# Stores of a context key job placed behind the row of a unit two further on

### Which function is being tuned?

```python
for i in range(NL):                                  # NL = 6, B = 4, H = 16, HD = 8
    xn = _adaln(x, noise_emb, n1_w[i], n1_b[i])
    q, k, v = jnp.split(xn @ qkv_w[i].T, 3, axis=-1)
    q = _rope(q.reshape(B, L, H, HD)); k = _rope(k.reshape(B, L, H, HD))
    x = x + _attn(q, k, v, src_mask).reshape(B, L, D) @ so_w[i].T
    xn = _adaln(x, noise_emb, n2_w[i], n2_b[i])
    q = _rope((xn @ cq_w[i].T).reshape(B, L, H, HD))
    k = _rope((context @ ck_w[i].T).reshape(B, LC, H, HD))     # the context keys
    v = (context @ cv_w[i].T).reshape(B, LC, H, HD)
    x = x + _attn(q, k, v, ctx_mask).reshape(B, L, D) @ co_w[i].T
    xn = _adaln(x, noise_emb, n3_w[i], n3_b[i])
    h = jax.nn.gelu(xn @ f1_w[i].T + f1_b[i], approximate=False)
    x = x + (h @ f2_w[i].T + f2_b[i])
```

### What does the change do?

SyncE's store of context key job i stands behind the row and the loads issued at unit i + 4 instead of unit i + 2. The stores of the last four jobs, instead of the last two, follow the loop over the units. Nothing else differs.

```diff
                     rows(u)
                     if u + LOADS_AHEAD < UNITS:
                         load(u + LOADS_AHEAD)
-                    if 0 <= u - 2 < len(later):
-                        store(NJ + u - 2)
-                for i in range(max(0, UNITS - 2), len(later)):
+                    if 0 <= u - 4 < len(later):
+                        store(NJ + u - 4)
+                for i in range(max(0, UNITS - 4), len(later)):
                     store(NJ + i)
                 for i in range(JB):
                     wait(sp, parts_out[i], written(i, len(jobs)))
```

### What did one profiled run look like?

The page is one execution under the profiler, slowest core; times in us unless marked ns, Lnnn a source line. Parts: engine busy times, 40 slices in busy tenths (PEclk is TensorE's granted clock), DMA queues, the critical chain, the costliest instruction groups (busy, mean ns, idle before and its releaser), DMA issues. The chain is left out here.

```text
span 4657.3 us, 87581 instructions
## 1 busy us (share of the span) xinstructions
PE 3724.9 (80%) x33692; PEld 1724.4 (37%) x33692; DVE 3016.8 (65%) x6165; ACT 2510.2 (54%) x3319; POOL 824.3 (18%) x832
## 2 busy tenths in 40 slices
PE   5999999957777886688866887768866888668879
PEld 2555555534533223332333223332233323232236
DVE  4666666653356984489655994579844895559931
ACT  3555555534244783457633774447823676337733
POOL 2434343320131002400032001310023000320000
PEclk9999999978877997889977998889977999779979
DMA  2000000012122212322122221222123121222201
GB/s 55 5 10 5 10 5 1 1 51 85 37 77 55 49 38 64 74 46 45 33 78 65 45 52 40 73 57 46 36 67 79 37 52 26 83 61 49 48 20 32
DMA packets 208528, 208.57 MB, mean 45 GB/s; under 512 B 29438, under 2 KB 179034, under 8 KB 206938
## 3 DMA queue, kind: packets, MB, share of 16 engines
q1 hardware_dynamic: 208090, 202.69, 18.3%
HBM read 137.55 MB, written 64.18 MB: 43 GB/s over the span
## 5 line engine op out<-in xcount | busy, mean ns | idle before, releaser
L1330 ACT ACTIVATE probs<-psum 128x1024 f32<-128x1024 f32 x1472 | 1496.7, 1025 | 633.7 <-PE psum L1189 616.1
L1351 DVE TENSOR_REDUCE mp<-psum 128x1 f32<-128x400 f32 (+1 forms) x3072 | 1601.7, 569 | 159.1 <-PE psum L1159 150.2
L1202 PE MATMUL psum<-probs,v_ctx 128*9 128x256 f32 (+1 forms) x9984 | 776.8, 384 | 0.0
L1159 PE MATMUL psum<-kst,qst 57*128 57x400 bf16 (+1 forms) x3072 | 534.5, 344 | 283.2 <-DVE mp L1351 212.3
L1189 PE MATMUL psum<-qst,kst 57*128 57x256 bf16 (+1 forms) x5888 | 596.4, 282 | 18.5 <-DMA qst<-srow 17.5
L839 DVE TENSOR_REDUCE mp<-psum 128x2 f32<-128x928 f32 (+1 forms) x256 | 287.3, 1122 | 305.1 <-PE psum L658 304.4
L328 POOL TENSOR_SCALAR rstd<-mv 128x2 f32<-128x2 f32 x84 | 19.1, 228 | 2323.9 <-DVE mv L353 2323.9
L1189 PEld LDWEIGHTS psum<-qst,kst 57*128 57x128 bf16 (+1 forms) x5888 | 180.4, 97 | 646.2 <-issue 549.2
L1364 DVE TENSOR_REDUCE nm<-psum 128x2 bf16<-128x512 f32 x448 | 288.8, 692 | 183.6 <-PE psum L1166 175.3
L787 ACT ACTIVATE probs<-psum 128x1024 f32<-128x1024 f32 (+1 forms) x256 | 248.1, 970 | 162.4 <-PE psum L684 156.3
L953 POOL TENSOR_TENSOR psumm<-psumm,probs 128x512 f32<-128x512 f32 x192 | 259.7, 1353 | 405.8 <-ACT probs L787 391.8
(11 more groups left out here) (203 smaller groups left out, 4807.3 us busy)
## 6 DMA issues: line engine op xcount, KB each, us to landing
kst<-k_ctx_parts SPq DMA_DIRECT2D x192, 200.1 KB
kst<-k_ctx_parts SPq DMA_DIRECT2D x192, 100.1 KB
qst<-q_parts SPq DMA_DIRECT2D x224, 56.0 KB
kst<-k_self_parts SPq DMA_DIRECT2D x192, 56.0 KB
qst<-q_ctx_parts SPq DMA_DIRECT2D x192, 56.0 KB
kst<-k_ctx_parts SPq DMA_DIRECT2D x192, 50.0 KB
l_moe_w<-in_L_w SPq DMA_DIRECT2D x32, 256.0 KB, 2.8
W<-in_layers SPq DMA_DIRECT2D x7, 1155.0 KB
```

Source lines behind the costliest of these rows:

```text
L1159: mm = pe.matmul(psum[:, bank(n + hh), 0:cut[c + 1] - cut[c]], qst[rows, r, j, qt * P:(qt + 1) * P], kst[rows, r, j, cut[c]:cut[c + 1]], s ...
L1202: mm = pe.matmul(psum[VW * c:VW * c + VC, AB, 0:S], v[0:n, b, t, 4 * quad + c, :], probs[0:n, m % NP, (2 * hh + j) * S:(2 * hh + j + 1) * ...
L1330: act.activation(probs[0:n, s % NP, :], psum[0:n, slot(("step", s)):slot(("step", s)) + 2, :].rearrange("p a n -> p (a n)"), ACT.Exp, scal ...
L1351: dve.tensor_reduce(mp[:, u % 2, 2 * j + qt, hh, c:c + 1], psum[:, bank(n + hh), 0:cut[c + 1] - cut[c]], op=ALU.max, axis=AX.X).then_inc(m ...
```

### What were the times without the change?

| | before |
|---|---|
| time, median of 3 (us) | 4657.65 (4656.03 to 4658.59) |
| profiled execution: time, span (us) | 4659.06, 4657.3 |
| TensorE matmul busy | 3724.9 us (80%) |
| VectorE busy | 3016.8 us (65%) |
| ScalarE busy | 2510.2 us (54%) |
| GpSimd busy | 824.3 us (18%) |
| mean granted TensorE clock | 0.902 |
| chain of waits: last matmuls | PE 3% |

### Faster or slower?

New time over old: 0.9671, so faster.

| | before | after |
|---|---|---|
| time, median of four (us) | 4656.84 (4653.53 to 4658.59) | 4503.26 (4501.94 to 4504.74) |
| ratio, 95% interval | | 0.9671 (0.9654 to 0.9688) |
| span of the profiled execution (us) | 4657.3 | 4500.2 |
| TensorE matmul busy (us) | 3724.9 | 3648.1 |
| rest of the span, without a matmul (us) | 932.4 | 852.1 |

The kernel became 153.6 us faster. The span fell by 157.1 us: 76.8 us because the same 33692 matmuls took less time, 80.3 us because TensorE was less often without one.

What follows compares the result with a forecast made beforehand. It took SyncE's in-order queue, blocked by unfinished stores, to hold up TensorE, with queue issues and VectorE's maxima limiting next. Gain 126 + 31 - 15 = 142 us gives 4515 us, range 4450 to 4580.

Steps and rivals of the forecast that it cites:

- A row held behind an unfinished store: SyncE's queue, self attention: a row ready at 1342.64 us starts at 1348.28, held 5.6 us behind the last part's store.
- Both waits vanish: TensorE, self attention: waits for load-ending zeros (13.0 us a layer) and for the row (8.0 us) should nearly vanish.
- 126 us for the waits: Self attention of six layers: TensorE's waits for zeros and row, 21.0 us a layer, would be saved.
- 31 us for the matmuls at the lower clock: Products after a wait for zeros, 1.90 us against 1.05: six stretches a layer at 0.85 us would give back 31 us.
- 15 us given back to new waits: Subtracted from the expected gain for new waits, with queue issues and VectorE's maxima named as the next limits.
- 5.9 us a unit: Self attention unit, 7.4 us before, would fall by 1.5 us to 5.9, above the queue's 4.7 us.
- The 142 us: Total predicted gain, 126 + 31 - 15 us, spread as 142/96 = 1.5 us a unit.
- Both limits that the prediction named: Next limits per unit: SyncE's nine issues, about 4.7 us at 0.52 each, and TensorE's wait for VectorE's maxima.
- The way to a slower kernel: ScalarE's high part waits 2 us a unit for a store to free one of three buffers: 4693 us; slower 0.03.

### Why was the prediction right, and which of its terms were off?

**The main cause.** Before the change the queue of SyncE stood still at the store of a job whose parts had not been written, and the row of a unit and the loads of the unit three further on stood behind it. One such stand in the first layer's self attention, with the queue's issues (SPq), ScalarE (ACT) and GpSimd (POOL):

```profile
1334.30 0.59 ACT L1283 ACTIVATE srow<-psum 65x512 bf16<-65x512 f32 x1 [0.85 <-PE psum L1175]
...
1335.74 0.58 SPq L1108 DMA_DIRECT2D k_ctx_parts<-hi_layers  x1
...
1340.72 0.54 ACT L1294 ACTIVATE mid_layers<-rest_layers 128x401 bf16<-128x401 f32 x1
...
1341.29 0.57 SPq L1108 DMA_DIRECT2D k_ctx_parts<-mid_layers  x1
1341.34 0.96 POOL L1433 TENSOR_TENSOR lo_layers<-rest_layers,mid_layers 128x401 bf16<-128x401 f32 x1 [0.56 <-ACT mid_layers L1294]
...
1342.32 0.52 SPq L1108 DMA_DIRECT2D k_ctx_parts<-lo_layers  x1
...
1342.88 0.52 SPq L1100 DMA_DIRECT2D qst<-srow  x1
```

The queue stood 4.97 us, from 1336.32 to 1341.29, for the middle part, which ScalarE finished at 1341.26, and then 0.46 us for the last part. The row behind them had been ready since 1334.89. What the queue waited for at the stores, over the launch, before and then after:

```profile
SPq L1108 <- ACT mid_layers L1294: 202.1, 85, 5.2
SPq L1108 <- POOL lo_layers L1433: 47.1, 94, 1.4
```

```profile
SPq L1108 <- POOL lo_layers L1433: 39.9, 66, 1.4
SPq L1108 <- ACT mid_layers L1294: 23.4, 47, 2.1
```

So it was above all ScalarE's middle part that held the queue, 202.1 us against 23.4 after, and not the last part from GpSimd, 47.1 against 39.9. Behind such a stand TensorE waited for the loads, ran much of the next stretch at half its clock, and lost time twice. With the stores two units later the queue found its data ready or nearly so, and the time fell from 4656.84 to 4503.26 us. That it was the block, and not a share of gain for each unit of distance, is shown by a kernel with the stores only one unit later, which took 4505.06 us. The Trainium skill, "DMA: Bandwidth & Descriptors", section "Anatomy of one DMA", says of the GpSimd path that a semaphore wait is done by the issuing sequencer ahead of dispatch; the trace agrees for SyncE's, which stood up to 5.2 us at one store.

**A row held behind an unfinished store: right, but not by the part named.** The prediction read that the row ready at 1342.64 us was held 5.6 us by the store of a last part right ahead of it. In those 5.6 us the queue stood only 0.12 us for that part: the rest went to the row of the unit before, its loads and the store's other parts, all late from the stand shown above.

**Both waits vanish: right.** The prediction said that the waits for the ends of loads and for rows would nearly vanish. Over the launch, the weight loads' waits for loads in this stage's line fell from 159.1 to 85.4 us, those for rows from 50.2 to 0.2. Of the 85.4 us that stay, 74.0 are one wait of 12.2 to 12.4 us at the start of each of the six stages, before the first store of a job; the other three, 11.4 us in all, lie ahead of the six layers.

**126 us for the waits: too much.** It added six layers of all the wait that the trace put down to a transfer, 21.0 us each. Those were waits of the weight loads, which go ahead of the matmuls, so part of such a wait lies under matmuls that are still running. The trace of the kernel before has the matmuls' own waits too, 1300 to 1450 us:

```profile
PE psum L1166 <- DMA qst<-zeros: 11.3, 5, 2.6
...
PE psum L1189 <- DMA qst<-srow: 2.2, 5, 0.9
```

These are 13.5 us a layer, 81 us in six, and the time that TensorE was without a matmul fell by 80.3 us. Over the launch the weight loads' waits fell by 123.7 us, about what had been added up, but the matmuls' own waits for the same transfers only by 82.3: from 148.4 to 83.6 us for loads and from 17.5 us to none for rows. One wait for a row shows the difference:

```profile
1343.53 0.83 PE L1235 MATMUL psum<-ctxT,W 128*128 128x400 f32 x2
...
1344.51 0.11 PEld L1189 LDWEIGHTS psum<-qst,kst 57*128 57x128 bf16 x4 [0.79 <-DMA qst<-srow]
1344.52 0.39 PE L1189 MATMUL psum<-qst,kst 57*128 57x256 bf16 x4
```

The weight load waited 0.79 us, but the matmul before it ended at 1344.36, so TensorE was without a matmul for 0.16 us.

**31 us for the matmuls at the lower clock: too little.** It counted the products of probabilities and values alone, 0.85 us in six stretches a layer, and named the jobs' matmuls only as perhaps some more. The whole stretch runs slower: at a granted clock of 0.50 in 6.2 us behind one wait, against 1.00 in a steady unit after the change. Matmuls of all kinds took 76.8 us less, 26.5 us of it in the self attention's products (145.0 to 118.5) and 27.9 us in the two matmuls of the jobs (112.6 + 93.7 to 94.5 + 83.9). The Trainium skill, "TensorE: Matmul & The Clock Gate", Part 1, lists two clock states, 1.2 and 2.4 GHz; the 0.50 and 1.00 of these stretches agree.

**Loads rather than rows.** The prediction took the two waits as terms of one kind, by their length. They are not: with the loads alone freed, by running them one unit further ahead, the kernel took 4533.13 us, 82% of the gain, though the weight loads' waits for rows grew to 75.2 us; the matmuls' own waits for rows there were 20.7 us. With the rows alone freed, issued by ScalarE, it took 4615.18 us, 28%, with ScalarE's cost of issuing them in it.

**What the clock goes with.** With the loads alone freed the matmuls were 67.9 us shorter than before, so most of the lower clock went with the long waits for loads, five of 2.2 to 2.8 us in the first layer. But it is not the load that matters: with the stores four units later the waits for loads and rows were as short as after the change, and the products still took 1.90 us behind 3.86 us of other idle time of TensorE. Nor did each long wait bring it: with the rows alone freed, one wait of 2.15 us for a load in the first layer was followed by 3.4 us at a granted clock of 1.00, and the matmuls were 27.0 us shorter in all, though the waits for loads came to 161.6 us. What decides it was not tried by itself.

**15 us given back to new waits, 5.9 us a unit: off, in part by the division.** A steady unit takes 5.20 us. The 142 us had been spread over all 96 units, but the first units of each stage gain nothing and the last ones little. Both limits that the prediction named are near after the change: the queue is issuing from 1332.54 to 1337.62 us and starts the next row at 1337.74, so it is free 0.12 us in 5.20 (its nine issues take 4.7 us, as estimated, and 5.1 with the gaps between them), and TensorE, busy in 4.54 of 5.20 us, still waits for VectorE's maxima, 0.45 us ahead of one set of products. Which of them sets the 5.20 us was not tried. The errors of the terms, 126 against 80.3 and 31 against 76.8, cancelled, which was luck, and the 15 us were not needed: 142 us were predicted, 153.6 measured.

**The way to a slower kernel: real, but not at this distance.** The prediction named the three buffers, whose reuse waits for a store. With the stores four units later ScalarE waited 353.1 us for them and the kernel took 4764.09 us in its one execution; with two units later its high parts waited for no store in the whole launch.

### What carries over to other kernels?

In a queue that issues in order, as SyncE's does here, a transfer whose data aren't ready holds all that stand behind it, and the price is paid by the engine that needs those. Look in the timeline for a transfer whose data were long there, and go back along the queue to the gap between its issues: the transfer after the gap is the one that blocked, and those right ahead of the late one may only be late themselves. Move the blocking store back by just the distance at which its data are written, and check from the other side that its buffer still comes free in time. A wait's length is not its worth: take the matmuls' own idle time and not that of the weight loads ahead of them, and add the slower matmuls behind it, which here turned 126 + 31 us into 80 + 77.

### What did the runs show that was not expected?

Half of the gain from a pure reordering of transfers was shorter matmuls, with a higher granted clock: 76.8 of 157.1 us. The clock stood at 0.50 for some 6 us, from 1.7 us after the end of a wait of 2.2 us for a load, though TensorE was busy in 6.11 of the 6.20 us. And more waits, if short, did no harm to it: 75.2 us of weight loads' waits for rows went with a launch mean of 0.917 once the long waits for loads were gone, against 0.902 in the kernel before, with 50.2 us of them beside the long ones.
